# The end of two mixtures of experts: buffers, load queues, adds and roots, in a kernel of eight layers on one Trainium2 core

## The chip, the core and the metric

The kernel runs on one NeuronCore of one Trainium2 chip. Its engines are TensorE (PE, matrix products), VectorE (DVE), ScalarE (ACT), GpSimd (POOL) and SyncE (SP, which only starts transfers here), and 16 DMA engines move data between the chip's memory and SBUF. The metric is the time of one execution of the whole program in microseconds; less is better. The profile is of one execution, taken by the hardware's profiler.

## The reference

The activation x is 8 batches of 512 rows of 128 numbers, so 4096 tokens. Eight layers add to it in turn, each on a layer norm of x. The two mixtures of experts, the second and the fourth layer, are the same function with the same weights:

```python
out = _swiglu(flat, shared_gate, shared_up, shared_down)
probs = softmax(flat @ router_w.T)
top_vals, top_idx = top_k(probs, 2)
top_vals = top_vals / (top_vals.sum(-1, keepdims=True) + 1e-09)
combine = sum(one_hot(top_idx, 7) * top_vals[..., None], axis=1)
for e in range(7):
    routed = routed + combine[:, e:e+1] * _swiglu(flat, routed_gate[e], routed_up[e], routed_down[e])
return out + routed
```

The order is: attention, mixture, attention, mixture, attention, feed-forward, linear attention, feed-forward. Each layer's input is `_layernorm(x)`, so whoever changes x last also has to leave each row's mean and one over the root of its variance plus 1e-5.

## The kernel before, in words

Each layer is one or more phases; a phase ends with a barrier of all engines and a clearing of its semaphores. x stays in SBUF as `g.x_all` (128 partitions, 32 tiles of 128 numbers, four tiles to a batch), its means and variances in `g.mean_var` and one over the root in `g.rstd`.

`dispatch_experts` (from L2175) is a mixture. It runs as two phases of the program, named moe1 and moe3 (names in the profile leave the number out). Work comes in units of 512 rows: units 1 to 8 are the batches for the shared expert, and 22 further units are slots, 512 rows that one routed expert has to process, gathered by router decision. GpSimd scatters the scaled result rows of the slots to the table `y_slots` in the chip's memory (L2358), which has for each token two rows of 128 numbers, one for each of its two experts. `stage` holds arriving weights (two sets of 1536 columns), `w_hi` and `w_lo` hold three sets each of their upper and lower parts for the matmuls.

The end of the mixture is what the change touches:

- SyncE waits until all 88 scatters of the turn have landed (`y_stored`), then loads for each batch b its two rows per token, k = 0 and k = 1, 256 KB each (L2310). They go to `pair(b, k)`, a ring of three places (`Y_RING`) in `stage`; from batch 4 on SyncE first waits for `summed`, TensorE's signal for batch b - 3.
- TensorE adds the two rows of a batch in PSUM by two matmuls with the identity (L2474), after a wait for that batch's loads and, from batch 3 on, for `added` of batch b - 2, since two PSUM banks take turns. It signals `summed`.
- VectorE adds PSUM to x (L2675, signals `added`), then takes the statistics of the batch before (`rows.take`, L166, four instructions) and aggregates those of the one before that (`rows.gather`, L171, four instructions).
- After the last batch VectorE works out all 32 tiles' roots at once in a chain of 13 small instructions (`root_all`, with L144 to L150 and L192): a first guess from the bits of the number, and three steps of Newton's method.
- The barrier, and then the next phase.

The other layers take the roots on GpSimd by batch: `rows.root` (L180 and L182) adds 1e-5 to four variances and raises them to the power -0.5, and `rows.finish` waits for the last.

The order of the work is the order of the code: each engine's program is a list, and semaphores join the lists.

```python
def pair(b, k=None):
    both_rows = stage[:].rearrange("p a w -> p (a w)")[:, (b - 1) % Y_RING * 2 * S:((b - 1) % Y_RING + 1) * 2 * S]
    return both_rows if k is None else both_rows[:, k * S:(k + 1) * S]
```

Of the kernel before, what the change touches and what calls it, by code (L numbers as in the profile page):

```python
# [20 lines left out]
ALU = mybir.AluOpType  # L21
# [2156 lines left out]
def dispatch_experts(nc, g, name, packed, slots, turn, wide):  # L2178
# [9 lines left out]
    T = TILES  # L2188
    UNITS = B + SLOT_TILES
    WIDE = [P, T, E]  # L2190
    Y_RING = 2 * W // (2 * S)
    with Phase(nc, name) as ph:
        stage = ph.sb("stage", [P, 2, W])
        w_hi = ph.sb("w_hi", [P, 3, W], F32R)
# [42 lines left out]
            ph.sem(k) for k in ("gu_ready", "gate_done", "h_done", "h_hi_done", "h_lo_done", "down_done", "acc_done",  # L2237
                                "out_ready", "out_taken"))
        y_stored, y_before = g.y_sent, 16 * TB * SLOT_TILES // 2 * turn
        y_loaded = [ph.sem(f"y_loaded{r}") for r in range(Y_RING)]  # L2240
        share_done, y_scaled = ph.sem("share_done"), ph.sem("y_scaled")
        c_done, summed, added = (ph.sem(k) for k in ("c_done", "summed", "added"))
        rows = RowStats(ph, g)
# [18 lines left out]

            return 0 if u <= B else slot_of(u) + 1

        def pair(b, k=None):

            both_rows = stage[:].rearrange("p a w -> p (a w)")[:, (b - 1) % Y_RING * 2 * S:((b - 1) % Y_RING + 1) * 2 * S]
            return both_rows if k is None else both_rows[:, k * S:(k + 1) * S]

        def w_part(part):  # L2270

# [2 lines left out]
        with nc.Block() as block:  # L2274
            @block.sync
            def _(sp):
                sp.dma_start(stage[:, 0, :], packed[0]).then_inc(stage_loaded[0], 16)
                sp.wait_ge(owner_done, 1)
                experts = [sp.value_load(owner_i[0:1, i:i + 1], min_val=1, max_val=E) for i in range(SLOT_TILES)]

                def load_weights(i):

                    wait(sp, w_done, 3 * i)
                    sp.dma_start(stage[:, (i + 1) % 2, :], packed[bass.ds(experts[i], 1)].rearrange("a p w -> p (a w)")
                                 ).then_inc(stage_loaded[(i + 1) % 2], 16)

                load_weights(0)
                load_weights(1)
                for k in range(4):
                    sp.wait_ge(sent[k], all_sent)  # L2290
                for i in range(SLOT_TILES):
                    if i >= 2:
                        load_weights(i)

                        sp.wait_ge(xp_ready, B + i - 1)
                        sp.wait_ge(share_done, i - 1)
                        sp.wait_ge(idx_done, i - 1)
                    sp.dma_start(xg[i % 2][:], slots[i * S:(i + 1) * S, :].rearrange("(p s) c -> p s c", s=TB)
                                 ).then_inc(xg_loaded[i % 2], 16)
                sp.wait_ge(w_done, 3 * (SLOT_TILES + 1))  # L2300
                if wide:
                    wide.load(sp)
                for r in range(2):
                    sp.wait_ge(y_stored[r], y_before + 16 * TB * SLOT_TILES // 2)
                for b in range(1, B + 1):

                    wait(sp, summed, b - Y_RING)
                    for k in range(2):
                        slot_y = g.y_slots[k * B * S:(k + 1) * B * S, :].rearrange("(p t) d -> p t d", t=T)
                        sp.dma_start(pair(b, k).rearrange("p (t d) -> p t d", t=TB), slot_y[:, (b - 1) * TB:b * TB, :]  # L2310
                                     ).then_inc(y_loaded[(b - 1) % Y_RING], 16)

            @block.gpsimd
            def _(pool):
# [6 lines left out]
                          ).then_inc(ids_set, 1)  # L2321
                pool.wait_ge(ids_set, 1)
                pool.wait_ge(pool_set, 3)
                pool.wait_ge(xs_done, T)

                pool.wait_ge(g.slots_emptied, 16 * SLOT_TILES * 2)
# [26 lines left out]
                for u in range(B + 1, UNITS + 1):  # L2353
                    i = slot_of(u)
                    pool.wait_ge(idx_done, i + 1)
                    pool.wait_ge(out_taken, u)
                    for s in range(TB):
                        pool.indirect_dma_start(g.y_slots, bass.IndirectOffsetOnAxis(ap=idx[:, i % 4, s:s + 1], axis=0),  # L2358
                                                y_tok[u % 2][:, s, :], None).then_inc(y_stored[u % 2], 16)

            @block.tensor
            def _(pe):
# [103 lines left out]
                turn_x(B + 1)  # L2466
                units(B + 1, UNITS)
                pe.wait_ge(h_done, C * UNITS)
                for b in range(1, B + 1):
                    pe.wait_ge(y_loaded[(b - 1) % Y_RING], 32 * ((b - 1) // Y_RING + 1))  # L2470

                    wait(pe, added, b - 2)
                    for k in range(2):
                        ins = pe.matmul(g.ps[:, G_BANK + b % 2, :], g.ident[:], pair(b, k), start=(k == 0), stop=(k == 1))  # L2474
                    ins.then_inc(summed, 1)

            @block.scalar
            def _(act):
# [56 lines left out]
                units(1, B)  # L2535
                high_x(B + 1)
                units(B + 1, UNITS)

            @block.vector
            def _(dve):  # L2540
# [127 lines left out]
                low_x(B + 1)  # L2668
                units(B + 1, UNITS)
                for b in range(1, B + 2):  # L2670
                    if b <= B:
                        dve.wait_ge(summed, b)
                        dve.wait_ge(out_taken, b)
                        x = batch_of(g.x_all, b)
                        dve.tensor_tensor(x, g.ps[:, G_BANK + b % 2, :].rearrange("p (t d) -> p t d", t=TB), x, ALU.add  # L2675
                                          ).then_inc(added, 1)
                    if b >= 2:
# [2 lines left out]
                    if b >= 3:  # L2680
                        rows.gather(dve, b - 2)
                rows.gather(dve, B)
                rows.root_all(dve, sm[:])


class Memory:
# [172 lines left out]
```

## Time and profile before

| what | value |
|---|---|
| median of 3 runs | 3909.65 us |
| the three runs | 3901.43 to 3912.69 us |
| the profiled execution's own time | 3905.73 us |
| its span | 3903.9 us |
| mean granted clock of TensorE | 0.936 |
| busy: TensorE, VectorE, ScalarE, GpSimd | 3374.6, 3198.5, 2479.4, 1265.6 us |

Engines are PE, PEld (TensorE's loading of weights), DVE, ACT, POOL and SP; a q behind a name is the engine's queue of transfers. L2474 is line 2474 of the kernel before. Times in the timeline run from the start of the span. The granted clock of TensorE is 0.50 at its lower level, 1.2 GHz, and 1.00 at its upper, 2.4 GHz. A busy share of the whole span mixes stages with other limits; what an end of a stage is worth is read in that stage.

### The profile page before, as it was taken

The page shows a single profiled execution, that of the slowest core. Times are in us where ns is not written, and L with a number is a line of the kernel's source. Part 1 is how long each engine was busy: PE and PEld are TensorE (multiplying, and loading weights), DVE is VectorE, ACT ScalarE, POOL GpSimd, SP SyncE. Part 2 cuts the span into 40 slices and gives each one's busy share as a digit, 9 for nine tenths or more (in the row PEclk, how much of TensorE's full clock was granted, in tenths as well). Part 3 has the DMA queues.
Part 4 walks back from the last instruction along what each step waited for, and adds up shares of the span by engine and source line. Part 5 has one row for each costly group of instructions (what it writes and reads, how often), then busy time and mean ns, then how long its engine had stood idle before and what let it go on. Part 6 is the DMA issues. An engine that isn't in the chain of part 4 may idle for free. (4 is left out here: it accounts for less than half of the span.)

```text
span 3903.9 us, 56888 instructions
## 1 busy us (share of the span) xinstructions
PE 3374.6 (86%) x17920; PEld 2093.4 (54%) x17920; DVE 3198.5 (82%) x7242; ACT 2479.4 (64%) x4540; POOL 1265.6 (32%) x990
## 2 busy tenths in 40 slices
PE   6888888787986999999999996889799999968875
PEld 4555555565753555555545544667466666643433
DVE  7999999765866898998898985668678888669994
ACT  4888888644742666666666663457379999852325
POOL 1000000144441666666666673545300000030111
PEclk8999999978997999999999997989899999988887
DMA  4222222112446776767667660134342222210000
GB/s 139 54 44 55 48 39 29 27 51 92 139 143 86 92 89 88 90 85 93 87 84 94 86 83 9 57 120 139 110 105 47 40 35 48 35 32 0 1 1 22
DMA packets 206306, 265.29 MB, mean 68 GB/s; under 512 B 95748, under 2 KB 107333, under 8 KB 205882
## 3 DMA queue, kind: packets, MB, share of 16 engines
q1 hardware_dynamic: 161146, 176.68, 22.7%
q10 hardware_dynamic: 35136, 63.98, 12.3%
q0 software_dynamic: 9728, 20.99, 1.6%
q8 instruction: 148, 2.42, 0.3%
q14 instruction: 148, 1.21, 0.1%
HBM read 102.77 MB, written 57.08 MB: 41 GB/s over the span
## 5 line engine op out<-in xcount | busy, mean ns | idle before, releaser
L1196 ACT ACTIVATE at_b_e<-ps 128x512 f32<-128x512 f32 x1024 | 584.7, 599 | 379.0 <-PE ps L1049 322.1
L1327 DVE TENSOR_REDUCE at_b_top<-ps 128x1 f32<-128x512 f32 x1024 | 661.5, 677 | 135.6 <-PE ps L1037 135.0
L649 ACT ACTIVATE at_a_e<-at_a_logits,at_a_neg_top 128x512 f32<-128x512 f32 x1024 | 656.3, 716 | 119.0 <-DVE at_a_neg_top L709 117.4
L922 POOL TENSOR_TENSOR at_b_e_pair<-at_b_e 128x1024 f32<-128x1024 f32 x252 | 595.9, 2384 | 313.9 <-PE ps L1075 311.1
L569 PE MATMUL ps<-at_a_in_k,at_a_in_q 96*128 96x512 f32 x1024 | 477.2, 492 | 142.4 <-DVE at_a_clipped L677 117.5
L1037 PE MATMUL ps<-at_b_k,at_b_q 96*128 96x512 f32 x1024 | 506.2, 500 | 48.1 <-DVE at_b_top L1327 25.6
L1049 PE MATMUL ps<-at_b_q,at_b_k 98*128 98x512 f32 x1024 | 428.2, 421 | 6.5 <-ACT at_b_e L1196 5.1
L705 DVE CUSTOM_DVE_ANT_0 at_a_logits<-ps,at_a_in_strip 128x512 f32<-128x512 f32 x512 | 340.7, 689 | 83.4 <-PE ps L569 33.5
L514 POOL COPY at_a_v<-at_a_in_v_all 128x128 f32<-128x128 f32 x64 | 34.7, 548 | 1061.6 <-PE ps L592 1061.6
L569 PEld LDWEIGHTS ps<-at_a_in_k,at_a_in_q 96*128 96x128 f32 x1024 | 185.1, 190 | 354.1 <-DVE at_a_clipped L677 207.7
L677 DVE TENSOR_SCALAR at_a_clipped<-ps 128x512 f32<-128x512 f32 x512 | 352.4, 688 | 19.4 <-PE ps L569 18.3
L1037 PEld LDWEIGHTS ps<-at_b_k,at_b_q 96*128 96x128 f32 x1024 | 197.9, 193 | 302.3 <-DVE at_b_top L1327 166.8
L699 DVE CUSTOM_DVE_ANT_0 at_a_logits<-at_a_clipped,at_a_in_decay_strip 128x512 f32<-128x512 f32 x512 | 347.2, 683 | 0.0
L2358 POOL DMA_INDIRECT y_slots<-moe_y_tok,moe_idx x176 | 210.8, 1198 | 252.8 <-DVE moe_y_tok L2630 212.0
L582 PE MATMUL ps<-ident,at_a_e 128*128 128x128 f32 x2048 | 289.0, 274 | 2.3 <-ACT at_a_in_eT_even L642 2.3
L582 PE MATMUL ps<-flip,at_a_e 128*128 128x128 f32 x2048 | 287.5, 273 | 0.2
L2514 ACT ACTIVATE moe_gate<-ps 128x512 f32<-128x512 f32 x240 | 143.5, 598 | 222.7 <-PE ps L2410 222.7
L582 PEld LDWEIGHTS ps<-ident,at_a_e 128*128 128x128 f32 x2048 | 249.0, 141 | 35.3 <-ACT at_a_e L649 2.5
L582 PEld LDWEIGHTS ps<-flip,at_a_e 128*128 128x128 f32 x2048 | 248.5, 141 | 32.5 <-issue 1.1
L1049 PEld LDWEIGHTS ps<-at_b_q,at_b_k 98*128 98x128 f32 x1024 | 195.5, 192 | 130.6 <-ACT at_b_e L1196 111.5
L2644 DVE TENSOR_TENSOR moe_h<-moe_gate,ps 128x512 f32<-128x512 f32 x240 | 164.8, 687 | 110.7 <-ACT moe_gate L2514 107.3
L1060 PE MATMUL ps<-at_b_e,at_b_v 128*32 128x512 f32 x2048 | 247.9, 602 | 1.7 <-ACT at_b_e L1196 1.7
(339 smaller groups left out, 6712.2 us busy)
## 6 DMA issues: line engine op xcount, KB each, us to landing
moe_stage<-in_moe_w SPq DMA_DIRECT2D x46, 768.0 KB, 4.3
at_b_q<-at_b_q_hi ACTq DMA_DIRECT2D x122, 256.0 KB, 5.3
at_b_k<-at_b_k_hi ACTq DMA_DIRECT2D x122, 256.0 KB, 7.0
at_b_q<-at_b_q_lo SPq DMA_DIRECT2D x62, 256.0 KB, 7.6
at_b_k<-at_b_k_lo SPq DMA_DIRECT2D x62, 256.0 KB, 8.2
slot_rows<-empty_slots SPq DMA_DIRECT2D x44, 288.0 KB, 5.4
moe_xg<-slot_rows SPq DMA_DIRECT2D x44, 288.0 KB, 4.5
at_a_in_q<-q_hi SPq DMA_DIRECT2D x128, 64.0 KB
```

The lines of the kernel that those rows point to most:

```text
L569: pe.matmul(g.ps[:, S_BANK + qb % 2, :], q4[r][0:KROWS, j, qb * P:(qb + 1) * P], k4[r][0:KROWS, j, :], start=True, stop=True).then_inc(s_r ...
L582: ins = pe.transpose(bank, block, g.ident[:] if decay else g.flip[:])
L649: act.activation(e[:, j, qb, :], logits[:, j % 2, qb, :], ACT.Exp, bias=neg_top[:, j % 2, qb:qb + 1]).then_inc(exp_done, 1)
L677: dve.tensor_scalar(clipped[:, qb, :], g.ps[:, S_BANK + qb % 2, :], -CLAMP, CLAMP, ALU.max, ALU.min).then_inc(clip_done, 1)
L699: dve.tensor_tensor_reduce(logits[:, j % 2, qb, :], clipped[:, qb, :], decay_strip[:, cols], 1.0, -3e38, ALU.mult, ALU.max, top[:, j % 2, ...
L705: dve.tensor_tensor_reduce(logits[:, j % 2, qb, :], g.ps[:, S_BANK + qb % 2, :], strip[:, j, cols], 1.0, -3e38, ALU.add, ALU.max, top[:, j ...
L922: pool.tensor_tensor(e_pair[:, j, :, :], e[r][:, j, 0:2, :], e[r][:, j, 2:4, :], ALU.add).then_inc(pair_done, 1)
L1037: pe.matmul(g.ps[:, bank, :], q4[r][0:KROWS, j, qb * P:(qb + 1) * P], k4[r][0:KROWS, j, :], start=True, stop=True).then_inc(s_ready, 1)
L1049: pe.matmul(g.ps[:, shifted_bank(n, kb), :], k4[r][0:KROWS + 2, j, kb * P:(kb + 1) * P], q4[r][0:KROWS + 2, j, :], start=True, stop=True). ...
L1060: ins = pe.matmul(g.ps[32 * j:32 * j + 32, PV_BANK, :], v4[r][:, kb, 32 * j:32 * j + 32], e[r][:, j, kb, :], start=(kb == 0), stop=(kb == ...
L1196: act.activation(e[r][:, j, b, :], g.ps[:, shifted_bank(n, b), :], ACT.Exp).then_inc(exp_done, 1)
L1327: dve.tensor_reduce(top[:, t, j, qb:qb + 1], g.ps[:, bank, :], AX_X, ALU.max).then_inc(max_done, 1)
```

## The change

Each of the eight batches gets a place of its own for its two result rows: batches 1 to 3 in `stage`, 4 to 7 in `w_hi`, 8 in `w_lo`, and a semaphore of its own (`y_loaded`), so no load waits for a batch that was summed. SyncE loads the rows k = 0, and ScalarE, on its own queue, the rows k = 1; both wait for all scatters first. The first two batches (`DIRECT`) are added to x by VectorE straight from SBUF, in two adds each; TensorE sums batches 3 to 8 only. `root_all` is gone; GpSimd takes the roots batch by batch, as the other layers do, behind its last scatter.

```diff
-    Y_RING = 2 * W // (2 * S)
+    DIRECT = 2
...
-        y_loaded = [ph.sem(f"y_loaded{r}") for r in range(Y_RING)]
+        y_loaded = [ph.sem(f"y_loaded{b}") for b in range(B)]
+        first_added = ph.sem("first_added")
...
+        def pair(b, k):
+
+            home, place = (stage[:], b - 1) if b <= 3 else (w_hi[:].bitcast(F32), b - 4) if b <= 7 else (w_lo[:].bitcast(F32), 0)
+            return home.rearrange("p a w -> p (a w)")[:, (2 * place + k) * S:(2 * place + k + 1) * S]
+
+        def load_y(eng, b, k):
+
+            slot_y = g.y_slots[k * B * S:(k + 1) * B * S, :].rearrange("(p t) d -> p t d", t=T)
+            eng.dma_start(pair(b, k).rearrange("p (t d) -> p t d", t=TB), slot_y[:, (b - 1) * TB:b * TB, :]
+                          ).then_inc(y_loaded[b - 1], 16)
...
                 for b in range(1, B + 1):
-
-                    wait(sp, summed, b - Y_RING)
-                    for k in range(2):
-                        slot_y = g.y_slots[k * B * S:(k + 1) * B * S, :].rearrange("(p t) d -> p t d", t=T)
-                        sp.dma_start(pair(b, k).rearrange("p (t d) -> p t d", t=TB), slot_y[:, (b - 1) * TB:b * TB, :]
-                                     ).then_inc(y_loaded[(b - 1) % Y_RING], 16)
+                    load_y(sp, b, 0)
...
+                rows.set_up(pool)
                 pool.wait_ge(xs_done, T)
...
+                for b in range(1, B + 1):
+                    rows.root(pool, b)
+                rows.finish(pool)
...
-                for b in range(1, B + 1):
-                    pe.wait_ge(y_loaded[(b - 1) % Y_RING], 32 * ((b - 1) // Y_RING + 1))
-
-                    wait(pe, added, b - 2)
+                for b in range(DIRECT + 1, B + 1):
+                    pe.wait_ge(y_loaded[b - 1], 32)
+                    if b - 2 > DIRECT:
+                        pe.wait_ge(added, b - 2)
...
+                for r in range(2):
+                    act.wait_ge(y_stored[r], y_before + 16 * TB * SLOT_TILES // 2)
+                for b in range(1, B + 1):
+                    load_y(act, b, 1)
...
                 for b in range(1, B + 2):
-                    if b <= B:
-                        dve.wait_ge(summed, b)
+                    x = batch_of(g.x_all, b) if b <= B else None
+                    if b <= DIRECT:
+                        dve.wait_ge(y_loaded[b - 1], 32)
                         dve.wait_ge(out_taken, b)
-                        x = batch_of(g.x_all, b)
+                        halves = [pair(b, k).rearrange("p (t d) -> p t d", t=TB) for k in range(2)]
+                        dve.tensor_tensor(x, x, halves[0], ALU.add).then_inc(first_added, 1)
+                        dve.wait_ge(first_added, b)
+                        dve.tensor_tensor(x, x, halves[1], ALU.add).then_inc(added, 1)
+                    elif b <= B:
+                        dve.wait_ge(summed, b - DIRECT)
+                        dve.wait_ge(out_taken, b)
...
                 rows.gather(dve, B)
-                rows.root_all(dve, sm[:])
```

In the changed kernel the lines have moved: the loads are recorded under the line that opens the phase's block (L2274), the matmuls are L2480, the two direct adds L2686 and L2688, the add from PSUM L2692.

SyncE's list at the end of the first mixture, before (the last two rows stand five times, for batches 4 to 8):

```order
L771 DMA at_b_in_gb<-in_b_gamma 128x128
L771 DMA at_b_in_gb<-in_b_beta 128x128
L2310 DMA moe_stage<-y_slots 128x512 [waits y_sent1,y_sent0]
L2310 DMA moe_stage<-y_slots 128x512 x5
L2310 DMA moe_stage<-y_slots 128x512 [waits moe1_summed]
L2310 DMA moe_stage<-y_slots 128x512
```

And now ScalarE's list at the same place, behind its last activations; SyncE's has the same four rows of loads:

```order
L2520 ACTIVATE moe_gate<-ps 128x512 [waits moe1_h_done,moe1_gu_ready]
L2504 ACTIVATE moe_h_hi<-moe_h 128x512 [waits moe1_down_done,moe1_h_done] x2
L2510 ACTIVATE moe_acc<-ps 128x512 [waits moe1_out_ready,moe1_down_done]
L2274 DMA moe_stage<-y_slots 128x512 [waits y_sent1,y_sent0]
L2274 DMA moe_stage<-y_slots 128x512 x2
L2274 DMA moe_w_hi<-y_slots 128x512 x4
L2274 DMA moe_w_lo<-y_slots 128x512
L2281 UNCONDITIONAL_BRANCH
```

Ten of sixteen loads went out behind a wait for TensorE; now none does, and each queue issues eight in a row.

VectorE's list from the last scaling of slot rows on, before, up to the fourth batch's add:

```order
L2630 TENSOR_SCALAR moe_y_tok<-ps,moe_share 128x128 x3
L2675 TENSOR_TENSOR x_all<-ps,x_all 128x512 [waits moe1_out_taken,moe1_summed] x2
L166 BN_STATS moe_row_stats<-x_all 128x6 [waits moe1_added]
L166 BN_STATS moe_row_stats<-x_all 128x6 x3
L2675 TENSOR_TENSOR x_all<-ps,x_all 128x512 [waits moe1_out_taken,moe1_summed]
```

And now, up to the third batch's add:

```order
L2640 TENSOR_SCALAR moe_y_tok<-ps,moe_share 128x128 x3
L2686 TENSOR_TENSOR x_all<-x_all,moe_stage 128x512 [waits moe1_out_taken,moe1_y_loaded0]
L2688 TENSOR_TENSOR x_all<-x_all,moe_stage 128x512 [waits moe1_first_added]
L2686 TENSOR_TENSOR x_all<-x_all,moe_stage 128x512 [waits moe1_out_taken,moe1_y_loaded1]
L2688 TENSOR_TENSOR x_all<-x_all,moe_stage 128x512 [waits moe1_first_added]
L166 BN_STATS moe_row_stats<-x_all 128x6 [waits moe1_added]
L166 BN_STATS moe_row_stats<-x_all 128x6 x3
L2692 TENSOR_TENSOR x_all<-ps,x_all 128x512 [waits moe1_out_taken,moe1_summed]
```

The first four adds wait for loads, not for TensorE; the third batch's add is the first that does. On GpSimd's list eight pairs of L180 and L182 follow the last scatter, each pair behind the aggregation of its batch.

## Rows read from the trace of the kernel before

**Rows 1.** Waits of the engines, window 1150 to 1183: us in total, times, longest us

```profile
DVE x_all L2675 <- PE ps L2474: 19.7, 6, 15.8
```

**Rows 2.** Waits of SyncE's queue, the same window

```profile
SPq L2310 <- PE ps L2474: 11.0, 5, 5.4
```

**Rows 3.** Timeline, first mixture's end: start, us, engine, line, instruction [idle before]

```profile
1152.44 17.79 SPq L2310 DMA_DIRECT2D moe_stage<-y_slots  x16
...
1156.75 9.69 PE L2474 MATMUL ps<-moe_stage,ident 128*128 128x512 f32 x16 [13.21 <-DMA moe_stage<-y_slots]
...
1160.54 0.69 DVE L2675 TENSOR_TENSOR x_all<-ps,x_all 128x512 f32<-128x512 f32 x1 [15.84 <-PE ps L2474]
...
1163.05 0.69 DVE L2675 TENSOR_TENSOR x_all<-ps,x_all 128x512 f32<-128x512 f32 x1 [1.82 <-PE ps L2474]
...
1164.77 0.69 DVE L2675 TENSOR_TENSOR x_all<-ps,x_all 128x512 f32<-128x512 f32 x1 [0.25 <-PE ps L2474]
...
1175.28 0.69 DVE L2675 TENSOR_TENSOR x_all<-ps,x_all 128x512 f32<-128x512 f32 x1 [0.40 <-PE ps L2474]
1175.88 0.86 DVE L166 BATCH_NORM_STATS2 moe_row_stats<-x_all 128x6 f32<-128x128 f32 x4
...
1176.94 0.84 DVE L166 BATCH_NORM_STATS2 moe_row_stats<-x_all 128x6 f32<-128x128 f32 x4
...
1182.16 0.09 DVE L1314 MEMSET at_b_ones<- 128x32 f32 x1 [0.94 <-PEq L77]
```

**Rows 4.** Timeline, second mixture's end

```profile
2783.77 17.23 SPq L2310 DMA_DIRECT2D moe_stage<-y_slots  x16
...
2806.28 0.69 DVE L2675 TENSOR_TENSOR x_all<-ps,x_all 128x512 f32<-128x512 f32 x1
...
2813.25 8.59 DVE L206 TENSOR_SCALAR in_a_xn<-x_all,mean_var,rstd 128x128 f32<-128x128 f32 x12 [1.04 <-PEq L77]
```

**Rows 5.** Line L2310: loads one and two, then load six of either turn

```profile
L2310 SPq DMA_DIRECT2D moe_stage<-y_slots x2: 327/380/433, 1152.4 to 1152.8; - x2
...
DMA to landing us min/median/max: 2.9/3.4/3.8
...
L2310 SPq DMA_DIRECT2D moe_stage<-y_slots x1: 432/432/432, 1154.7 to 1154.7; - x1
...
DMA to landing us min/median/max: 5.5/5.5/5.5
...
L2310 SPq DMA_DIRECT2D moe_stage<-y_slots x1: 432/432/432, 2786.0 to 2786.0; - x1
...
DMA to landing us min/median/max: 5.1/5.1/5.1
```

**Rows 6.** Windows, six loads in flight: PE, PEld, DVE, ACT, POOL, PEclk, DMA share, GB/s

```profile
1153.44:1159.19 5.75, 2.44 (x3) 1.17 (x4) 0.00 (x0) 0.00 (x0) 0.00 (x0) 0.50 0.82 268
2784.77:2790.02 5.25, 1.88 (x3) 0.88 (x4) 0.00 (x0) 0.00 (x0) 0.00 (x0) 0.50 0.89 289
```

**Rows 7.** Windows around the rise of TensorE's clock, first turn

```profile
1161.75:1162.00 0.25, 0.25 (x2) 0.01 (x1) 0.00 (x0) 0.00 (x0) 0.00 (x0) 0.57 0.37 98
1162.00:1162.25 0.25, 0.25 (x2) 0.18 (x1) 0.00 (x0) 0.00 (x0) 0.00 (x0) 1.00 0.80 254
```

**Rows 8.** Timeline, end of the layer before the first mixture, GpSimd and VectorE

```profile
775.30 0.65 DVE L1959 TENSOR_TENSOR x_all<-ps,x_all 128x512 f32<-128x512 f32 x1
...
780.07 1.04 POOL L182 TENSOR_TENSOR rstd<-out_a_row_var,out_a_row_half 128x4 f32<-128x4 f32 x1
...
781.95 0.35 DVE L2654 TENSOR_SCALAR moe_xs<-x_all,mean_var,rstd 128x128 f32<-128x128 f32 x1 [3.64 <-PEq L77]
```

**Rows 9.** Line L2616: ns of one, min, median, max

```profile
L2616 DVE TENSOR_TENSOR moe_h_lo<-moe_h,moe_h_hi x240: 676/685/734, 825.6 to 2771.8; 128x512 fp32r<-128x512 f32 x120
```

**Rows 10.** Windows: the loads' quickest quarter microsecond, and ScalarE's queue in attention

```profile
2787.20:2787.45 0.25, 0.00 (x0) 0.00 (x0) 0.00 (x0) 0.00 (x0) 0.00 (x0) 0.50 1.06 393
...
1685.00:1686.00 1.00, 1.00 (x10) 0.53 (x4) 0.48 (x2) 0.22 (x1) 0.60 (x2) 1.00 1.10 246
```

More of the change, by code:

```diff
@@ L2263, in w_load @@
             return 0 if u <= B else slot_of(u) + 1
-        def pair(b, k=None):
-            both_rows = stage[:].rearrange("p a w -> p (a w)")[:, (b - 1) % Y_RING * 2 * S:((b - 1) % Y_RING + 1) * 2 * S]
-            return both_rows if k is None else both_rows[:, k * S:(k + 1) * S]
+        def pair(b, k):
[5 more added lines that the diff above has]
+                          ).then_inc(y_loaded[b - 1], 16)
         def w_part(part):
```

## The prediction

> **What bounds the kernel now.** I read the granted clock and span first, then the waits of the two stretches in which the experts' results are gathered, then their timeline, the transfers' landings, and the windows. The stage touched is small. Each of the two mixtures ends with a stretch from the first load of a result row (1152.44 in the first, 2783.77 in the second) to the first instruction of the next phase (1182.16 and 2813.25) [rows 3, 4]: 29.7 and 29.5 us, 1.5% of the span together. So the whole effect has to come from 59 us.
>
> Inside it the reader is to see a chain. Both the loads and the adds hang on TensorE: VectorE sat 19.7 us waiting for L2474 [rows 1], and SyncE's queue waited 11.0 us for it, five times, which is the ring of three buffers: the loads of batches 4 to 8 go out only after the matmuls of batches 1 to 5 [rows 2]. TensorE itself starts at 1156.75, 4.31 us after the first load went out [rows 3], at the lower of its two levels (1.2 GHz, 0.50); it comes up to 2.4 GHz at about 1161.96, 5.2 us later, in the slice that shows 0.57 before the one that shows 1.00 [rows 7]. At the low level a batch of two matmuls takes long: the first add starts 3.79 us after TensorE's start, the second 2.51 us after that (part low, part high), the third 1.72 us later, all high [rows 3]. I measure the stretch by the start of the eighth add: 1175.28 - 1152.44 = **22.84 us** in the first turn, 2806.28 - 2783.77 = **22.51 us** in the second [rows 3, 4]. From there to the next phase it is 6.88 and 6.97 us.
>
> **The change part by part, for one turn.**
>
> 1. *A buffer for each batch.* SyncE's five waits go. All sixteen loads are in flight at once, and after that their pace is set by the 16 DMA engines. With six loads in flight the trace shows 268 GB/s in the first turn and 289 in the second, at a DMA share of 0.82 and 0.89 [rows 6], and the sixth load, issued at 1154.71 and 2786.03, landed after 5.5 and 5.1 us [rows 5]: the third batch is there 7.77 and 7.36 us after the first issue. Six loads are 1.573 MB, 5.87 us at 268 and 5.44 us at 289; what is left is a fixed 1.9 us in both turns. By this form the eighth batch (4.194 MB) is there at 1.9 + 15.65 = 17.5 us in the first turn.
>
> 2. *Loads from two queues.* Sixteen issues by one queue would take 16 x 0.45 = 7.3 us (the sixth went out 2.27 us after the first [rows 3, 5]), so already SyncE alone would issue faster than the engines carry. Two queues halve an issue time that is hidden. I leave the landings as they were. The unknown is whether two queues alter the rate. The nearest rows bound it: 393 GB/s in the best quarter microsecond of these same loads, and 246 GB/s when ScalarE's queue carries the next attention's copies at a share of 1.10 [rows 10]. They put batch 3 at 1.9 + 4.0 = 5.9 us or 1.9 + 6.4 = 8.3 us. I take the 7.77 and 7.36 of the same loads. The Trainium skill, DMA: Bandwidth & Descriptors, Issuing engines are not separate DMA queues, states that transfers started by several engines run on the same 16 DMA engines and interleave, so that this saves only the time to issue them; by that rule this part is worth nothing, as in my sum. The same page, Where 436 GB/s comes from, puts a core's share of HBM at some 358 GB/s; an estimate by that figure brings batch 3 at 6.3 us and the whole gain to about 6.7 us instead of the sum below.
>
> 3. *The first two batches summed by VectorE.* Four adds from SBUF take the place of two from PSUM. The nearest row, VectorE's subtraction with both operands in SBUF and the same shape, is 685 ns [rows 9]; two in a chain are 1.45 us with the semaphore between them. Batch 1 is there at 4.3 us and done at 5.8; batch 2 lands at 1.9 + 3.9 = 5.8 and is done at 7.3; its statistics and those of batch 1 lie before the third add, which cannot start before 11 us (next item). So the 2.9 us of adds are covered by VectorE's idle time. Were that cover gone, they would cost 2 x (1.45 - 0.60) = 1.7 us.
>
> 4. *What TensorE then does.* It has six batches instead of eight, but it starts at batch 3's landing and not at batch 1's, again at the low level, since it has been idle longer. The first add followed the second load's landing (1152.8 + 3.8 [rows 5]) by 0.1 + 3.79 us, so the third batch's add starts at 7.77 + 0.1 + 3.79 = 11.66 us, the fourth 2.51 us on, and batches 5 to 8 at 1.72 us each (6.88): eighth add at **21.05 us** in the first turn, and with 7.36 at **20.64 us** in the second. The loads are not what is late: batch 8 is needed at 19.3 us and there at 17.5. VectorE is not late either: an add, a batch's statistics and the aggregation of one are 0.60 + 1.06 = 1.66 us [rows 3], below 1.72. So 22.84 - 21.05 = 1.79 us and 22.51 - 20.64 = 1.87 us: **3.7 us** in both turns. Most of what the ring cost is given back by TensorE's late start at half clock: what is late next is the same matmul chain.
>
> 5. *Roots by batch on GpSimd.* It removes 13 small instructions in a chain behind the last aggregation on VectorE and adds 16 on GpSimd. The same code stands at the end of the layer before the first mixture: last add at 775.30, last root 780.07 + 1.04 = 781.11, next phase 781.95, that is 6.65 us from the last add on [rows 8]. The power alone takes 1.04 us for one batch, and the last batches' roots are queued one behind another there, so that most of what VectorE's chain took comes back. Against 6.88 and 6.97 us [rows 3, 4] this gives 0.23 + 0.32 = **0.55 us**. Bounds: nothing, and 0.8 us.
>
> 6. *Small things.* The memset of the -0.5 lies in front of a wait for the normalised rows; ScalarE has nothing else to do where it now waits and issues; semaphores are cleared in runs. Each at nothing, under 0.3 us together.
>
> **Sum.** 3.7 + 0.55 = **4.2 us less**. Against the profiled execution's own 3905.73 us that is 3901.5; the median of the runs stands 3.9 us above it, at 3909.65, and against that I forecast **3905.5 us**, 0.11% less. About 0.3%, 11.7 us, is what a measurement of this kernel can tell from no change, so this is forecast as no difference.
>
> **Rivals.**
>
> *Faster: TensorE is up early, or the loads come quicker.* For it: the rate of 393 GB/s was there for moments, and the clock's rise is known only for a stretch that began at another moment. With all six batches at the high level the eighth add starts at 7.87 + 6 x 1.72 + 0.1 = 18.3 us (17.9 in the second turn): 4.5 + 4.6 + 0.55 = 9.7 us less, 3900.0. With the quick loads too (5.9) it is 16.4 us in both, 6.4 + 6.1 + 0.55 = 13 us less, 3896.6; this is the floor, because VectorE's own work up to that add is no shorter (7.3, some 0.8 for the first statistics, and 5 x 1.66: 16.4 us). Against it: TensorE was at 0.50 for 5.2 us of unbroken work before [rows 7], and it is idle 3.5 us longer now. Chance 10%.
>
> *Slow transfers.* With the 246 GB/s of [rows 10] batch 3 lands at 8.3 us, and the eighth add starts at 21.6 in both turns: 1.2 + 0.9 + 0.55 = 2.7 us less, 3907. It can't be told from my forecast by the time, only by the landings. Chance 6%.
>
> *Slower: TensorE stays at the low level to the end of the gather.* The start is 3.5 us later and the work a quarter less, so less of it can be done at the high level. A batch costs 3.44 us instead of 1.72 there, so the eighth add starts at 11.66 + 5 x 3.44 = 28.9 us, in the second turn 28.5: 6.0 + 6.0 - 0.55 = 11.4 us more, **3921 us**. It decides from a little over one more low batch in a turn on (1.72 us against a gain of 1.79). Against it: the work is six batches of unbroken matmuls, more than the 5.2 us after which the clock came up before. Chance 4%.
>
> My own case has 80%: 3905.5.
>
> **Range and chances.** The floor is 3896.6, the slow transfers give 3907; the three runs lie from 3901.4 to 3912.7 around their median, and TensorE coming up one batch late in one turn adds 1.7 us. I give 3897 to 3913. Faster by over 0.3% needs the floor, or part of it with luck in the measurement: 7%. Slower by over 0.3% needs the low level throughout both turns, or the next phase to start badly: 5%. Within: 88%.
>
> **What the next profile would show.** Sixteen issues with no wait for L2480's matmuls, half of them on ScalarE's queue; the third batch landing 7.4 to 7.8 us after the first issue; TensorE's first matmul there, at 0.50, and the rise some 5 us later; four adds on SBUF of about 0.69 us, done before 8 us; the eighth add at 20.6 to 21.1 us; GpSimd's last root 5.8 us behind it, and the next phase 6.65 us behind it. I am wrong if the third batch lands outside 5.9 to 8.3 us, if the rise comes much before or after 5.2 us of work, if the transfers of batches 4 to 8 hold up TensorE, or if anything outside the two stretches moves by more than the few microseconds between runs.

## The result, and the profile after

The changed kernel took **3924.43 us** (median of 4 runs, 3920.8 to 3929.93), the kernel before 3909.91 (4 runs): a ratio of 1.0043, with an interval of 1.0031 to 1.0056. The forecast was 3905.5, no difference; it came out 14.5 us slower by the medians, outside the range of 3897 to 3913. The profiled execution's span is 15.1 us longer than before, with nearly the same mean clock (before: 3903.9 and 0.936):

```profile
core 0: 3919.0 us, clock 0.935
```

The timeline of the first mixture's end, changed kernel (columns as in [rows 3]):

```profile
1156.62 1.28 SPq L2274 DMA_DIRECT2D moe_stage<-y_slots  x3
1156.62 1.32 ACTq L2274 DMA_DIRECT2D moe_stage<-y_slots  x3
...
1160.30 0.69 DVE L2686 TENSOR_TENSOR x_all<-x_all,moe_stage 128x512 f32<-128x512 f32 x1 [11.43 <-DMA moe_stage<-y_slots]
...
1163.79 3.44 PE L2480 MATMUL ps<-moe_stage,ident 128*128 128x512 f32 x4 [16.08 <-DMA moe_stage<-y_slots]
...
1167.27 0.69 DVE L2692 TENSOR_TENSOR x_all<-ps,x_all 128x512 f32<-128x512 f32 x1 [3.41 <-PE ps L2480]
...
1168.99 0.69 DVE L2692 TENSOR_TENSOR x_all<-ps,x_all 128x512 f32<-128x512 f32 x1
...
1175.86 0.69 DVE L2692 TENSOR_TENSOR x_all<-ps,x_all 128x512 f32<-128x512 f32 x1
...
1180.66 1.04 POOL L182 TENSOR_TENSOR rstd<-moe_row_var,moe_row_half 128x4 f32<-128x4 f32 x1
1191.14 0.09 DVE L1314 MEMSET at_b_ones<- 128x32 f32 x1 [12.24 <-PEq L77]
```

Read it from the end. The last root is done at 1180.66 + 1.04 = 1181.70, and the next phase starts at 1191.14. For 9.4 us no engine computes anything; in the kernel before the same last step was 0.94 us of idle [rows 3]. Ahead of that hole all went better than forecast: the eighth add is 1175.86 - 1156.62 = 19.24 us behind the first load (forecast 21.05, before 22.84). The second mixture's end is the same, where the eighth add is 2810.82 - 2791.56 = 19.26 us behind the first load:

```profile
2791.56 1.34 ACTq L2274 DMA_DIRECT2D moe_stage<-y_slots  x3
...
2810.82 0.69 DVE L2692 TENSOR_TENSOR x_all<-ps,x_all 128x512 f32<-128x512 f32 x1
...
2815.63 1.04 POOL L182 TENSOR_TENSOR rstd<-moe_row_var,moe_row_half 128x4 f32<-128x4 f32 x1
2826.14 1.80 POOL L241 MEMSET at_a_in_q<- 128x2048 f32 x1 [9.48 <-POOLq L77]
...
2826.19 1.91 DVE L206 TENSOR_SCALAR in_a_xn<-x_all,mean_var,rstd 128x128 f32<-128x128 f32 x2 [12.32 <-PEq L77]
```

So a mixture's end, first load to next phase, is 34.52 and 34.63 us, against 29.72 and 29.48 before: 4.8 + 5.15 = **9.95 us** of the 15.1.

What fills the hole is not in the timeline, since a queue's own instructions are not counted as busy. The line that opens the phase's block holds them. The changed kernel, first turn (duration in ns, start in us):

```profile
L2281 SPq DRAIN  x1: 122/122/122, 1160.6 to 1160.6; - x1
L2281 ACTq DRAIN  x1: 150/150/150, 1161.0 to 1161.0; - x1
L2281 PEldq DRAIN  x1: 2587/2587/2587, 1173.3 to 1173.3; - x1
L2281 DVEq DRAIN  x1: 535/535/535, 1178.4 to 1178.4; - x1
...
L2281 POOLq DRAIN  x1: 8552/8552/8552, 1181.9 to 1181.9; - x1
L2281 SPq EVENT_SEMAPHORE  x1: 17/17/17, 1190.6 to 1190.6; - x1
```

Every engine ends a phase with a DRAIN and then meets the others. GpSimd's takes **8.55 us**, starts behind the last root, and ends at 1190.45; at 1190.6 the barrier opens. The kernel before had it too, and it lay in the trace that the prediction was made from. The same line there, first turn:

```profile
L2274 ACTq DRAIN  x1: 626/626/626, 1142.2 to 1142.2; - x1
L2274 POOLq DRAIN  x1: 13102/13102/13102, 1146.6 to 1146.6; - x1
L2274 SPq DRAIN  x1: 122/122/122, 1170.3 to 1170.3; - x1
L2274 PEldq DRAIN  x1: 2027/2027/2027, 1173.3 to 1173.3; - x1
...
L2274 DVEq DRAIN  x1: 17/17/17, 1181.5 to 1181.5; - x1
L2274 SPq EVENT_SEMAPHORE  x1: 17/17/17, 1181.6 to 1181.6; - x1
```

There GpSimd had nothing to do after its last scatter, so its DRAIN ran from 1146.6 to 1159.7, under the transfers, and the barrier waited for VectorE at 1181.5. And the layer whose end the prediction took for comparison [rows 8] had none worth seeing, though its roots were on GpSimd (kernel before, line L1912); no scatter is in that phase:

```profile
L1912 POOLq DRAIN  x2: 34/36/38, 781.3 to 3430.4; - x2
```

A DRAIN's recorded time includes what its engine still has to finish: the 13102 ns above began before the last scatter had ended, at 1151.11, and 8.6 us of them lie behind it. The Trainium skill, VectorE: DVE Perf Modes, The DRAIN you can't avoid, tells, besides the pipeline flush of VectorE, of DRAINs of about 12 ns on all engines, which belong to the runtime's code before and after the program. That is another place than a phase's end. Here the DRAINs at the end of a phase took from 17 ns to 13.1 us in the rows above, so that figure can't be carried over to them.

### The profile page after: what moved, and what is told of

It is laid out like the page before. It is cut to its first block and busy times, and to the rows that moved or that the text cites. A ratio compares the mean times of both kernels' runs of the same rounds, so it can differ in the third digit from the quotient of the medians.

```text
span 3919.0 us, 56868 instructions
## 1 busy us (share of the span) xinstructions
PE 3366.2 (86%) x17904; PEld 2091.9 (53%) x17904; DVE 3198.9 (82%) x7220; ACT 2479.8 (63%) x4540; POOL 1290.4 (33%) x1024
```

## The experiments

The second and third columns count from the first load, to the eighth add and to the next phase, first and second turn; the ends are those of the profiled execution.

| kernel | eighth add | next phase | behind the eighth add | median, ratio to before |
|---|---|---|---|---|
| before | 22.84 / 22.51 | 29.72 / 29.48 | 6.88 / 6.97 | |
| changed | 19.24 / 19.26 | 34.52 / 34.63 | 15.28 / 15.37 | 3924.43, 1.0043 [1.0031, 1.0056] |
| e1 roots back | 19.56 / 19.17 | 26.46 / 26.16 | 6.90 / 6.99 | 3905.52, 0.9986 [0.9975, 0.9998] |
| e2 roots only | 22.68 / 22.09 | 37.95 / 37.46 | 15.27 / 15.37 | 3926.70, 1.0044 [1.0027, 1.0061] |
| e3 drain early | 20.50 / 20.74 | 27.29 / 27.61 | 6.79 / 6.87 | 3902.46, 0.9983 [0.9973, 0.9992] |
| e10, e3 again | 19.61 / 19.90 | 26.40 / 26.77 | 6.79 / 6.87 | 3905.39, 0.9994 [0.9985, 1.0003] |
| e4 one queue | 21.09 / 21.14 | 28.00 / 28.14 | 6.91 / 7.00 | one run, 3905.1 |
| e5 drain before last unit | 19.71 / 20.05 | 26.82 / 27.25 | 7.11 / 7.20 | one run, 3922.02 |
| e9 drain in the middle | 20.47 / 19.81 | 34.45 / 33.88 | 13.98 / 14.07 | one run, 3919.21 |
| e6 no direct adds | 20.72 / 20.91 | 27.52 / 27.79 | 6.80 / 6.88 | 3900.41, 0.9992 [0.9982, 1.0001] |
| e8 buffers only | 20.54 / 20.81 | 27.44 / 27.80 | 6.90 / 6.99 | 3902.35, 0.9996 [0.9987, 1.0006] |
| e7 TensorE kept busy | 17.78 / 17.95 | 24.57 / 24.82 | 6.79 / 6.87 | 3897.42, 0.9979 [0.9970, 0.9988] |
| e11, e7 again | 17.52 / 18.17 | 24.30 / 25.04 | 6.78 / 6.87 | 3899.01, 0.9977 [0.9966, 0.9987] |

Medians are compared through the ratio, since the kernel before itself had 3909.3, 3904.3 and 3907.9 on the three chips used (e1 to e4; e5 to e8; e9 to e11). The kernels with one run are used for their timelines only.

**e1, roots back on VectorE.** Against the changed kernel:

```diff
-                rows.set_up(pool)
...
-                for b in range(1, B + 1):
-                    rows.root(pool, b)
-                rows.finish(pool)
...
+                rows.root_all(dve, sm[:])
```

> The change with the roots back on VectorE (one chain for all 32 tiles) and nothing on GpSimd behind its last scatter; buffers, two queues and direct adds as in the change. Theory D, GpSimd's drain at the phase's end takes 8.55 us beyond its last instruction and the roots moved it onto the path: the drain goes back to some 13.1 us that begin before the last scatters and end about 7 us after the first load's issue, hidden; the next phase starts 6.9 us after the eighth add instead of 15.3; each turn is 19.25 + 6.9 = 26.1 us from the first load to the next phase (29.6 before, 34.6 with the change), so about 7 us less than before: 3903, ratio 0.998. Rival Q, the loads on ScalarE's queue or the buffers in w_hi and w_lo delay the barrier: the next phase still starts 15 us after the eighth add and the kernel stays slower than before by 0.4%.

18.9 us come back by the medians, 16.5 of them in the two ends, and the next phase follows the eighth add by 6.9 us again. The DRAIN starts early and is long, since it also waits for the queued scatters (it ends 8.6 us behind the last of them, under the loads):

```profile
L2281 POOLq DRAIN  x2: 13097/13097/13097, 1150.7 to 2776.3; - x2
```

**e2, the roots alone,** on the kernel before, with the same three lines on GpSimd and without `root_all`:

```diff
+                rows.set_up(pool)
...
+                for b in range(1, B + 1):
+                    rows.root(pool, b)
+                rows.finish(pool)
...
-                rows.root_all(dve, sm[:])
```

> The kernel before with only the roots moved to GpSimd by batch; ring of three, one queue, TensorE sums all eight. Theory D: first load to eighth add 22.5 to 22.9 us as before, last root 5.8 us after it, then a drain of 8.55 us; next phase 15.3 us after the eighth add instead of 6.9, so 8.4 us more in each turn, about 17 us more than before: 3927, ratio 1.0043. Rival Q: the roots are harmless, the next phase starts 6.65 us after the eighth add as at the end of the layer before, 0.5 us less than before in both turns: ratio 1.000.

The whole loss is in this part: 15.27 and 15.37 us from the eighth add, the same DRAIN, as theory D had it.

```profile
L2274 POOLq DRAIN  x2: 8546/8549/8552, 1185.0 to 2819.2; - x2
```

**e3, the DRAIN early,** the changed kernel with one line between the last scatter and the roots:

```diff
+                pool.drain()
                 for b in range(1, B + 1):
                     rows.root(pool, b)
```

> The change plus one explicit drain on GpSimd behind its last scatter and before the first root. Theory D in the form that the drain is a flush owed once for the scatters: the explicit drain takes about 8.6 us beside the loads, done by 7.5 us after the first issue, before the first root can start (12.5 us), and the drain at the phase's end takes some 40 ns; next phase 6.65 us after the eighth add, each turn 19.25 + 6.65 = 25.9 us, about 7.4 us less than before: 3902, ratio 0.998. Theory D in the form that every drain behind a GpSimd instruction costs 8.55 us once a phase has used scatters: the time is that of the change, 0.4% over before. Rival Q: the same as the change too, but with a short drain at the end.

This settles that it is the DRAIN and not the roots, GpSimd's power or the barrier. The long one is now the explicit one under the transfers, and the phase's own costs 47 ns:

```profile
L2363 POOLq DRAIN  x2: 13093/13100/13108, 1148.2 to 2776.1; - x2
...
L2281 POOLq DRAIN  x2: 47/47/47, 1180.6 to 2808.7; - x2
```

With that the roots on GpSimd follow the forecast's shape: 6.79 and 6.87 us from the eighth add, where 6.65 was forecast and VectorE's chain takes 6.88 and 6.97. They are worth 0.1 us a turn. The eighth add came at 20.50 and 20.74 us, and not at the 19.25 that was expected, because TensorE's clock rose later (part 4 below). The ratio of 0.9983 did not hold in full when the same kernel was run again (e10): 0.9994, with an interval that includes 1.

**e5 and e9, how the DRAIN's length comes about.** Both are the changed kernel with the explicit `pool.drain()` elsewhere, and none behind the last scatter. e5:

```diff
                 for u in range(B + 1, UNITS + 1):
                     i = slot_of(u)
+                    if u == UNITS:
+                        pool.drain()
```

> Edit: the changed kernel with an explicit pool.drain() placed ahead of the last unit's four scatters, so that only four scatters lie between that drain and the phase's end; the roots are on GpSimd and nothing drains before them. Theory D1 (the 8.55 us of GpSimd's DRAIN at the phase's end is a fixed price, due once there has been any indirect DMA since the last DRAIN): the phase's end drain still takes 8.5 us, next phase 15.3 us behind the eighth add, span near 3919. Theory D2 (the price grows with the number of scatters since the last DRAIN): four scatters instead of all of the phase's cost far less, under 2 us, and the next phase follows the eighth add by 6.8 to 8 us, span near 3902. The explicit drain itself falls in a pause of GpSimd under either; if it took 13 us or more it could hold back the last four scatters, and the first load would go out later.

The rows of e5's lines, the phase's DRAIN and then the explicit one, and under them from its timeline the last scatter ahead of the explicit one:

```profile
L2281 POOLq DRAIN  x2: 376/376/376, 1189.6 to 2827.7; - x2
...
L2359 POOLq DRAIN  x1: 11373/11373/11373, 1145.6 to 1145.6; - x1
```

```profile
1147.74 0.96 POOL L2363 DMA_INDIRECT y_slots<-moe_y_tok,moe_idx  x1 [0.30 <-issue]
```

A fixed price is out: with four scatters since the last DRAIN the phase's own takes 376 ns. But the explicit one ends at 1145.6 + 11.37 = 1156.97, 8.27 us behind the scatter ahead of it, and holds back the last four scatters (the first of them starts at 1157.72); the first load goes out at 1163.81 instead of 1156.62. The price is paid in another place: theory D2 had the phase's end right, but not its span near 3902, which is 3920.1. e9 puts the DRAIN between the 64 scatters of tokens and the 88 of results:

```diff
+                pool.drain()
                 for u in range(B + 1, UNITS + 1):
```

> Edit: the changed kernel with an explicit pool.drain() between the 64 scatters of the tokens and the 88 scatters of the results, where GpSimd waits 29 us for the first result anyway; nothing drains between the last scatter and the roots. Theory D2 (the DRAIN takes about 56 ns for each indirect DMA issued since the last DRAIN, from 8546 ns for 152 and 376 ns for 4): the explicit one takes 3.6 us beyond the last scatter of the tokens and is hidden; the one at the phase's end takes 88 x 56 = 4.9 us, so the next phase starts 6.8 + 4.9 = 11.7 us behind the eighth add, 3.6 us less than in the changed kernel in each turn, and the time is 7 us below the changed kernel's, 3912 to 3919. Theory D1 (a fixed price, due when there has been any larger number of scatters): 8.5 us at the end as before, 15.3 us from the eighth add, time 3919 to 3926.

The same three rows of e9:

```profile
L2281 POOLq DRAIN  x2: 7236/7236/7236, 1182.0 to 2818.1; - x2
...
L2356 POOLq DRAIN  x1: 18750/18750/18750, 909.3 to 909.3; - x1
```

```profile
921.75 0.96 POOL L2339 DMA_INDIRECT slot_rows<-moe_xs,moe_pos  x1 [0.30 <-issue]
```

Beyond the last scatter or, where GpSimd is idle by then, from its own start, the DRAIN takes 0.38 us for 4 scatters, 909.3 + 18.75 - 922.71 = 5.34 for 64, 7.24 for 88, 8.27 for 148 and 8.55 for 152. That is 82 to 94 ns a scatter up to 88, which my 56 ns (8.55 over 152) missed, and 56 ns at 148 and 152. So neither expectation had the size: 4.9 us was expected, 7.24 came. Why 152 cost less than 152 x 82 = 12.5 us stays open, and so does what GpSimd does in this time. It isn't waiting for data: in the changed kernel the last scatter lies 26 us ahead of the DRAIN, and the loads, which wait for all 88 result scatters to land, lie between them. Nor does the price shrink by itself in these 26 us: in the kernel before, right behind the last scatter, it was 8.6 us too.

**e4, one queue,** e1 with both loads of a batch issued by SyncE:

```diff
                 for b in range(1, B + 1):
                     load_y(sp, b, 0)
+                    load_y(sp, b, 1)
...
-                for r in range(2):
-                    act.wait_ge(y_stored[r], y_before + 16 * TB * SLOT_TILES // 2)
-                for b in range(1, B + 1):
-                    load_y(act, b, 1)
```

> As the first kernel of this call (roots on VectorE), with both rows of each batch loaded by SyncE's queue. If two queues save only issue time: third batch landed 7.2 us after the first issue as with two, eighth add at 19.3 to 19.8 us. If the second queue raised the transfer rate: third batch at 7.4 to 7.8 us and eighth add 0.5 us or more later.

TensorE starts at 8.28 and 7.82 us behind the first issue, against 7.02 and 7.09 in e1, so 1.3 and 0.7 us later, and the eighth add comes 1.5 and 2.0 us later; the rest is the moment at which the clock rose. This is the second expectation, with a third batch at 8.2 and 7.7 us for its 7.4 to 7.8. Windows of e4 from the first loads on, and then those of the changed kernel (columns as in [rows 6]):

```profile
1156.00:1158.00 2.00, 0.00 (x0) 0.00 (x0) 0.00 (x0) 0.00 (x0) 0.00 (x0) 0.50 0.82 225
1158.00:1160.00 2.00, 0.00 (x0) 0.00 (x0) 0.87 (x2) 0.00 (x0) 0.00 (x0) 0.50 0.89 312
1160.00:1162.00 2.00, 0.00 (x0) 0.00 (x0) 0.52 (x1) 0.00 (x0) 0.00 (x0) 0.50 0.88 283
1162.00:1164.00 2.00, 0.42 (x1) 0.45 (x2) 1.85 (x5) 0.00 (x0) 0.00 (x0) 0.50 1.02 380
1164.00:1166.00 2.00, 2.00 (x3) 0.72 (x3) 0.32 (x2) 0.00 (x0) 0.00 (x0) 0.50 1.06 394
```

```profile
1159.00:1161.00 2.00, 0.00 (x0) 0.00 (x0) 0.69 (x1) 0.00 (x0) 0.00 (x0) 0.50 1.03 360
1161.00:1163.00 2.00, 0.00 (x0) 0.00 (x0) 1.94 (x3) 0.00 (x0) 0.00 (x0) 0.50 0.95 338
1163.00:1165.00 2.00, 1.21 (x2) 0.72 (x3) 0.86 (x5) 0.00 (x0) 0.00 (x0) 0.50 1.05 405
1165.00:1167.00 2.00, 2.00 (x3) 0.80 (x3) 0.00 (x0) 0.00 (x0) 0.00 (x0) 0.55 1.06 392
1167.00:1169.00 2.00, 2.00 (x6) 0.95 (x5) 1.73 (x10) 0.00 (x0) 0.00 (x0) 1.00 1.01 372
```

One queue (first issue at 1155.30, all sixteen out 8.4 us later) gives 225 to 312 GB/s up to 6.7 us, 380 in the window in which the last two loads go out, and 394 after. Two queues (first issue at 1156.62) have all sixteen out in 4.3 us and reach 338 to 405 from 2.4 us on. As one queue comes to the same rate once enough loads are out, the quicker issue can explain the gain; whether a second queue adds something of its own in the first microseconds was not tested.

**e6, no direct adds,** e3 with `DIRECT = 0`, and **e8, the buffers alone** (e4 with `DIRECT = 0`):

```diff
-    DIRECT = 2
+    DIRECT = 0
```

> Edit: as the version with an early drain (roots on GpSimd, all the rest of the change), but TensorE sums all eight batches (DIRECT = 0), VectorE none. Theory of the prediction: the late start at the low clock gives back what VectorE's two batches save, so the two versions end alike: TensorE starts at about 4 us instead of 7.1 behind the first load's issue, the clock rises 3 to 5 us after that, the eighth add starts at 19.5 to 21 us against 20.5 and 20.7 there; time within 1.5 us of 3902.5. Rival: the direct adds are what made the gather faster, because six batches need less time than eight: the eighth add starts at 22 us or later and the time is 3 us or more above the early drain's.

> Edit: of the change only the buffer for each batch: all sixteen loads from SyncE's queue, TensorE sums all eight batches, roots on VectorE. My sum: the ring's waits are what the change takes away, so this alone should have most of the gain of the gather: TensorE starts at 4.3 us behind the first issue, the adds follow at 8.1, 10.6, then every 1.72 us unless a batch is not there, the eighth at 20.9 us (before 22.8 and 22.5); next phase 6.9 us behind it; time 3905 to 3908 against 3909.5. Rival: with one queue the batches come later than TensorE wants them (the third landed at 8.2 and 7.7 us in the version with one queue), the adds are spaced by the landings, and the eighth add is at 22 us or later, no gain.

The buffers alone bring 2.3 and 1.7 us of gather, and the second queue adds nothing to them (e6 against e8). The direct adds on top of both bring a mean of 1.0 us a turn: 19.84 us over the twelve ends of the changed kernel, e1, e3, e5, e9 and e10, which lie from 19.17 to 20.74, against 20.72 and 20.91. With two ends on one side and this spread on the other the size is not well known. In the total (0.9992 for e6, 0.9983 and 0.9994 for the version with the direct adds) a difference of this size can't be told. The theory's equal ends were thus nearly right, and the rival's 22 us did not come. For e8 the sum was right within 0.4 us, the rival with batches spaced by the landings wrong: its adds follow every 1.72 us from the second on.

**e7 and e11, TensorE kept busy,** e3 with 17 matmuls whose result nobody reads ahead of the third batch (added work, nothing left out):

```diff
                 pe.wait_ge(h_done, C * UNITS)
+                for _ in range(17):
+                    pe.matmul(g.ps[:, U_BANK, :], g.ident[:], w_lo[:, 2, 0:S].bitcast(F32), start=True, stop=True)
                 for b in range(DIRECT + 1, B + 1):
```

> Edit: as the version with an early drain, plus 17 matmuls of 128x512 whose result nobody reads (into a free bank, from weights no longer needed), between the last unit's transposes and the third batch, so that TensorE is not idle before the experts' results arrive. Theory C (TensorE's low clock at the start of the gather is what sets the eighth add): the granted clock stays at 1.00 through the pause, a batch takes 1.72 us from the first on, the first TensorE add starts 2.0 us behind the third batch's landing instead of 3.8, and the eighth at 17.6 us instead of 20.5 and 20.7: about 3 us less a turn, 6 us less in all against the early drain's version, 3896 to 3898. Rival C1: the clock falls all the same, or the matmuls end too late and hold up the third batch: the eighth add at 20 us or later, time at 3902 or above. Rival C2: then the loads are what is late (the last ones land at 12 to 13 us behind the first issue), which would put the eighth add at 17.6 all the same; only a landing after 16 us would change it.

> Edit: none against the version with an early drain; it is run again beside the version that keeps TensorE busy, on the same chip. Its first measurement gave a ratio of 0.9983 to the kernel before, 6.8 us less; I expect 0.998 to 0.999, 4 to 8 us less than the kernel before, and 3 to 6 us more than the version with the idle matmuls.

> Edit: none against the version with an early drain and 17 matmuls that keep TensorE busy; run again beside the early drain alone. Theory C (each turn is 2.7 us shorter up to the eighth add, 17.8 and 17.9 us instead of 20.5 and 20.7): 5 to 6 us below the version with the early drain alone, ratio to the kernel before 0.997. Rival: the matmuls take from the clock elsewhere (the mean granted clock lower in the next phase), and the two versions end within 2 us of each other.

The granted clock stays up through the pause in e7, where the changed kernel's windows above show 0.50 until TensorE has worked for some time:

```profile
1145.00:1150.00 5.00, 5.00 (x13) 2.15 (x12) 1.11 (x4) 0.00 (x0) 3.82 (x4) 1.00 0.16 52
1150.00:1155.00 5.00, 5.00 (x13) 2.22 (x12) 0.00 (x0) 0.00 (x0) 1.93 (x3) 1.00 0.14 45
1155.00:1160.00 5.00, 4.54 (x11) 1.71 (x9) 2.30 (x4) 0.00 (x0) 0.00 (x0) 1.00 1.01 335
1160.00:1165.00 5.00, 3.95 (x9) 1.82 (x10) 3.09 (x15) 0.00 (x0) 0.09 (x1) 1.00 1.05 392
```

The first add from PSUM then comes 2.0 us behind TensorE's start instead of 3.5 to 3.8, and the eighth at 17.5 to 18.2 us. Beside e10 on one chip e11 is 6.4 us quicker (3899.01 against 3905.39), where 5 to 6 were expected. Between e7 and e3, which ran on different chips, the ratios differ by 0.0004 only, 1.6 us. So the size is known from the ends and not from the totals: against e10 e11 gained 2.1 and 1.7 us a turn up to the eighth add, against e3 e7 gained 2.7 and 2.8; the other 2.6 us of the 6.4 aren't attributed. Twice the ratio to the kernel before is 0.998, with intervals below 1: this version beats both kernels. The early drain alone, e10, missed its expected 4 to 8 us below the kernel before: it was 2.5 us below. The rival, that the clock is paid back elsewhere, is out: in the 500 us behind each gather the granted clock is 0.94 and 0.97 in e11 and in e10, and the mean over the span is 0.941 against 0.937.

## Why the prediction was wrong

- **The step that failed is part 5, the roots.** It read the end of a layer whose phase has no indirect transfer, and took 6.65 us behind the eighth add, with bounds of nothing and 0.8 us gained. Measured: 15.28 and 15.37, so 16.8 us lost in the two turns. The question left out was what else stands on GpSimd's list behind its last instruction. A step that is moved to an engine delays everything there that comes after it, the phase's DRAIN too. The rows of line L2274 gave both its length and its cover: from 1146.6 to 1159.7, with 21.8 us to spare. None of the rivals had it; the one that ended slower named the clock, which did not stay low. With the DRAIN moved away (e3) the roots on GpSimd were worth 0.1 us a turn, where the sum had 0.23 and 0.32.
- **Part 1, buffers: right in kind, too small.** SyncE's waits went. Between the bounds of 5.9 and 8.3 us for the third batch, TensorE started at 7.17 and 7.18 us, not 7.87 and 7.46. The 268 and 289 GB/s were the rate of six loads that one queue was still issuing for part of the window, and not what the DMA engines can carry. The rate of 393 GB/s, which I had for a quarter of a microsecond only, was nearly that of whole microseconds here (338 to 405 in the windows above). The last load went out at 1160.32 and landed 10.0 us later, 13.7 us behind the first issue instead of 17.5. The estimate by the 358 GB/s that the prediction cites from the Trainium skill (DMA: Bandwidth & Descriptors, Where 436 GB/s comes from) had batch 3 at 6.3 us, 0.8 too early, and the windows here went above that rate, up to 405; the measurement decides. That its 6.7 us of gain are near the gathers' 6.85 is chance, since the clock's earlier rise made up what the later landing took.
- **Part 2, two queues: wrong as "a hidden issue time".** With one queue the third batch is 0.7 to 1.3 us later (e4 against e1), and issuing all sixteen took 8.4 us and not 7.3. The rule of the Trainium skill cited there (DMA: Bandwidth & Descriptors, Issuing engines are not separate DMA queues), that more issuing engines save only the time to issue, is not contradicted by this: part of that time was what TensorE's start hung on. It was worth nothing only where TensorE begins with the first batch (e6 against e8).
- **Part 3, direct adds: right.** Four adds of 0.69 us, done at 5.8 + 0.69 = 6.5 us and so before the 7.3 of the sum, all under TensorE's wait.
- **Part 4, TensorE: right in mechanism, mis-sized.** It started at half clock, its first batch took 3.44 us. But the clock rose at the end of that batch and not 5.2 us in: in the windows of the changed kernel it is 0.55 in 1165 to 1167 and 1.00 after, with TensorE at work since 1163.79, and the second add came 1.72 us behind the first and not 2.51. In e3 it came up within the next batch (second add 2.8 us behind the first, eighth at 20.5). So the forecast's 21.05 lay just beyond the slow end of a spread of 19.2 to 20.7. Of the 1.81 us by which the first turn's eighth add was early, 0.70 are the earlier start, 0.31 the first batch and 0.79 the second. What decided the moment was not tested, so the changed kernel's 19.24 is in part luck. The 3.7 us of the sum measured 3.60 + 3.25 = 6.85 us.
- **Part 6** and the barrier: nothing seen.
- **The sum again:** -6.85 for the gathers and +16.8 for the DRAINs is +9.95 us, as the two ends show. Of the 14.5 us between the medians, 4.6 lie elsewhere. In the profiled pair 5.15 us do: 4.2 more ahead of the first gather (its first load went out at 1156.62 and not at 1152.44), 1.2 less between the two ends, 2.2 more behind the second. Other kernels whose code ahead of the first gather is the same differ there by as much (1153.9 to 1158.4), so these are not put down to the change; what makes them was not tested.

## What to carry to other kernels

Before work is moved to another engine, list what that engine does between its last instruction and the barrier, its queue's own instructions too, and with start and end: a DRAIN of GpSimd behind indirect transfers was long here (8.55 us behind 152 of them), and free only as long as nothing waited for GpSimd. If work must follow the scatters on GpSimd, an explicit drain right behind the last scatter puts the price under a wait that is there anyway (e3); ahead of the last scatters it holds them back (e5). Ask first what the move is worth without the DRAIN: here 0.1 us a turn. An analog from another phase holds only if that phase has the same kinds of instruction on the engine, not just the moved ones.

## What the runs showed of the hardware that was not expected

- GpSimd's DRAIN after indirect DMAs took 0.38, 5.34, 7.24 and 8.55 us for 4, 64, 88 and 152 of them since the DRAIN before, and 34 to 47 ns after none, with GpSimd idle (e3's last, and line L1912 before). Those ahead of a phase's own DRAIN had landed some 25 us before it began, and it was as long as right behind the last of them.
- Seventeen matmuls whose result nobody reads, in a pause of 16 us, kept the granted clock at 1.00 and brought the eighth add 1.7 to 2.8 us forward in each turn; in the whole it was 6.4 us (e11 against e10, one chip) and 1.6 us by the ratios of e7 and e3 (two chips).
- Sixteen loads of 256 KB from two queues ran at 338 to 405 GB/s from 2.4 us behind the first issue on; from one queue at 225 to 312 up to 6.7 us, and at 380 to 394 after.
